# GNN product and token sums in three rounded passes, one six-column power a pair, maximum and subtraction over two banks

## What was changed

All of it lies in the middle stage, but for the split of W1 ahead of it.

- x is split into a high and a low fp32r part (ACT copies, DVE subtracts), and x times W1 becomes three fp32r passes. W1 is split once.
- y and w are split the same way, with the copies (yH, wH) on ACT and the subtractions (yL, wL) on POOL; the token sums become three fp32r passes, and come one step later (lag 9).
- The three powers of a pair (two columns each) become one of six columns, on values of three different pairs. The shift of the second norm moves from two POOL instructions to one on DVE.
- PSUM is declared as four pairs of banks. The maximum and the subtraction of the logits each read both banks of a pair in one instruction.
- The order of steps on each engine is rearranged.

```diff
-        bank = [ctx.enter_context(nc.psum_tensor(f"bank{i}", [P, 512], F32)) for i in range(8)]
+        banks = [ctx.enter_context(nc.psum_tensor(f"banks{i}", [P, 2, 512], F32)) for i in range(4)]
+        bank = [banks[i // 2][:, i % 2, :] for i in range(8)]
...
-        W1 = sb("W1", [P, KC, D])
+        W1H = sb("W1H", [P, KC, D], F32R)
+        W1L = sb("W1L", [P, KC, D], F32R)
...
                 def part_high():
+                    v.tensor_copy(W1H[:, :, :], w1[:, :, :])
                     then(v.tensor_copy(CH[:, :, :], c_f[:, :, :]))
                 def part_low():
+                    v.tensor_tensor(W1L[:, :, :], w1[:, :, :], W1H[:, :, :].bitcast(F32), ALU.subtract)
...
-            BX, BY, BZ, BL, BW, BS = 0, 1, 2, 3, 5, 6
+            BX, BY, BL, BZ, BW, BS = 0, 1, 2, 4, 5, 6
             U = 8
-            LAG = 8
+            LAG = 9
...
+                    s, r2, r4, gslot, t0 = at_pair(turn, j, 0)
+                    if inside(s, PAIRS + 4):
+                        if inside(s, PAIRS):
+                            pool.wait_ge(aggr1, s + 1)
+                        if inside(s - 4, PAIRS):
+                            pool.wait_ge(aggr2, s - 3)
                         gate(pool)
-                        pool.tensor_scalar(var2[:, r2, :], mv2[:, r2, :, 1], LN_EPS, 1.0, ALU.add,
-                                           ALU.mult).then_inc(var2_ready, 1)
-                        at_least(pool, y_ready, n - 3)
-                        pool.wait_ge(var2_ready, n + 1)
-                        pool.tensor_tensor(root2[:, r4, :], var2[:, r2, :], minus_half[:, 0:2],
-                                           ALU.pow).then_inc(pow2_ready, 1)
-                        pool.wait_ge(pow2_ready, n + 1)
+                        pool.tensor_scalar(squares[:, r2, 0:4].rearrange("p (a t) -> p a t", a=2), mv[:, r2, :, :, 1],
+                                           LN_EPS, 1.0, ALU.add, ALU.mult).then_inc(var_ready, 1)
+                    if inside(s - 2, PAIRS):
+                        pool.wait_ge(norm2_ready, s - 1)
                         gate(pool)
-                        for t in range(2):
-                            last = pool.tensor_scalar(shift2[:, r4, t:t + 1], mv2[:, r2, t, 0:1],
-                                                      root2[:, r4, t:t + 1], -1.0, ALU.mult, ALU.mult)
-                        last.then_inc(root2_ready, 1)
-                    n, r2, r4, gslot, t0 = at_pair(turn, j, 1)
-                    if inside(n, PAIRS):
-                        pool.wait_ge(norm2_ready, n + 1)
-                        gate(pool)
-                        pool.tensor_scalar(norm2c[:, r2, :], norm2[:, r2, :], NORM_EPS * NORM_EPS, 1.0, ALU.max,
+                        pool.tensor_scalar(squares[:, r2, 4:6], norm2[:, r2, :], NORM_EPS * NORM_EPS, 1.0, ALU.max,
                                            ALU.mult).then_inc(norm2c_ready, 1)
-                        at_least(pool, unit_ready, n - 3)
-                        pool.wait_ge(norm2c_ready, n + 1)
-                        pool.tensor_tensor(rootn[:, r4, :], norm2c[:, r2, :], minus_half[:, 0:2],
-                                           ALU.pow).then_inc(rootn_ready, 1)
+                    n, r2, r4, gslot, t0 = at_pair(turn, j, 6)
+                    if inside(n, PAIRS):
+                        at_least(pool, sums_in, n - 3)
+                        pool.wait_ge(yH_ready, n + 1)
+                        pool.tensor_tensor(yL[:, r4, :, 0:D], y[:, r2, :, 0:D], yH[:, r4, :, 0:D].bitcast(F32),
+                                           ALU.subtract).then_inc(yL_ready, 1)
+                    s, r2, r4, gslot, t0 = at_pair(turn, j, 0)
+                    if inside(s, PAIRS + 4):
+                        at_least(pool, z_ready, s - 3 if inside(s - 4, PAIRS) else 0)
+                        at_least(pool, unit_ready, s - 5)
+                        at_least(pool, y_ready, s - 7)
+                        if inside(s - 2, PAIRS):
+                            pool.wait_ge(norm2c_ready, s - 1)
+                        pool.wait_ge(var_ready, s + 1)
+                        pool.tensor_tensor(roots[:, r4, :], squares[:, r2, :], minus_half[:, :],
+                                           ALU.pow).then_inc(pow_ready, 1)
+                    n, r2, r4, gslot, t0 = at_pair(turn, j, 8)
+                    if inside(n, PAIRS):
+                        at_least(pool, sums_in, n - 1)
+                        pool.wait_ge(wH_ready, n + 1)
+                        pool.tensor_tensor(wL[:, r2, :], w[:, r2, :], wH[:, r2, :].bitcast(F32),
+                                           ALU.subtract).then_inc(wL_ready, 1)
...
-                        at_least(pool, sums_in, n - 1)
+                        at_least(pool, w_turned, 2 * n - 2)
+                        at_least(pool, wL_ready, n - 1)
...
+                    n, r2, r4, gslot, t0 = at_pair(turn, j, 5)
+                    if inside(n, PAIRS):
+                        at_least(v, y_ready, n - 1)
+                        v.wait_ge(pow_ready, n + 5)
+                        v.scalar_tensor_tensor(shift2[:, r2, :], mv[:, (j - 5) % 2, 1, :, 0], -1.0,
+                                               roots[:, r4, 2:4], ALU.mult, ALU.mult).then_inc(shift2_ready, 1)
...
+                    n, r2, r4, gslot, t0 = at_pair(turn, j, 6)
+                    if inside(n, PAIRS):
+                        at_least(v, shifted, n)
+                        v.wait_ge(logits_done, 2 * n + 2)
+                        v.reduce_max(top[:, :], heads(banks[BL // 2].rearrange("p t n -> p (t n)")),
+                                     AX).then_inc(top_ready, 1)
...
-                    shift(1)
+                        at_least(v, z_done, n - 1)
+                        v.wait_ge(xTH_ready, n + 1)
+                        v.tensor_tensor(xTL[:, r2, :], bank[BX][:, :], xTH[:, r2, :].bitcast(F32),
+                                        ALU.subtract).then_inc(xTL_ready, 1)
+                    n, r2, r4, gslot, t0 = at_pair(turn, j, 6)
+                    if inside(n, PAIRS):
+                        at_least(v, w_ready, n - 1)
+                        v.wait_ge(top_ready, n + 1)
+                        v.tensor_tensor(heads(e[:, r2, :]), heads(banks[BL // 2].rearrange("p t n -> p (t n)")),
+                                        top[:, :].unsqueeze(2).to_broadcast([P, 2 * HEADS, SLICES]),
+                                        ALU.subtract).then_inc(shifted, 1)
...
-                        act.wait_ge(shifted, 2 * n + 2)
+                        act.wait_ge(shifted, n + 1)
                         act.activation(e[:, r2, :], e[:, r2, :], ACT.Exp).then_inc(exp_ready, 1)
+                    n, r2, r4, gslot, t0 = at_pair(turn, j, 6)
+                    if inside(n, PAIRS):
+                        at_least(act, sums_in, n - 3)
+                        act.wait_ge(y_ready, n + 1)
+                        act.activation(yH[:, r4, :, 0:D], y[:, r2, :, 0:D], ACT.Copy).then_inc(yH_ready, 1)
                     n, r2, r4, gslot, t0 = at_pair(turn, j, 5)
                     if inside(n, PAIRS):
-                        at_least(act, sums_in, n - 3)
-                        act.wait_ge(root2_ready, n + 1)
+                        at_least(act, y_turned, n - 1)
+                        at_least(act, yL_ready, n - 1)
+                        act.wait_ge(shift2_ready, n + 1)
                         for t in range(2):
-                            last = act.activation(y[:, r4, t, 0:D], x1[:, gslot, t0 + t, :], ACT.Identity,
-                                                  bias=shift2[:, r4, t:t + 1], scale=root2[:, r4, t:t + 1])
+                            last = act.activation(y[:, r2, t, 0:D], x1[:, gslot, t0 + t, :], ACT.Identity,
+                                                  bias=shift2[:, r2, t:t + 1], scale=roots[:, r4, 2 + t:3 + t])
                         last.then_inc(y_ready, 1)
+                    n, r2, r4, gslot, t0 = at_pair(turn, j, 8)
+                    if inside(n, PAIRS):
+                        at_least(act, sums_in, n - 1)
+                        act.wait_ge(w_ready, n + 1)
+                        act.activation(wH[:, r2, :], w[:, r2, :], ACT.Copy).then_inc(wH_ready, 1)
+                    n, r2, r4, gslot, t0 = at_pair(turn, j, 0)
+                    if inside(n, PAIRS):
+                        at_least(act, z_done, n - 1)
+                        act.wait_ge(x_turned, n + 1)
+                        act.activation(xTH[:, r2, :], bank[BX][:, :], ACT.Copy).then_inc(xTH_ready, 1)
...
+                    def token_sums(t):
+                        n, r2, r4, gslot, t0 = at_pair(turn, j, 9)
+                        if inside(n, PAIRS):
+                            rows = LAST_ROWS if isinstance(n, int) and n >= PAIRS - 2 else P
+                            if t == 0:
+                                pe.wait_ge(yL_ready, n + 1)
+                                pe.wait_ge(wL_ready, n + 1)
```

(133 more changed lines are left out.)

135 lines of the change are left out of this document (35 added, 100 removed).

## The computation

```python
# x: 50000 x 256; 12500 edges; 8 heads x 64 slices; LN is a layer norm without weights
neigh_mean = segment_sum(LN(x)[src], dst) / max(deg, 1)
h   = relu(concat(LN(x), neigh_mean) @ W + b)                 # 50000 x 256
x1  = x + h / max(norm(h), 1e-12)
y   = LN(x1)
w   = softmax(((y @ W_x + b_x) @ W_slice + b_slice) / temp)    # per head over 64 slices: 50000 x 512
tok = (y @ W_fx + b_fx)^T w, per head, divided by the sums of w
out = x1 + ((attention of tok over the slices)^T w) @ W_out + b_out
```

## Baseline

| what | value |
|---|---|
| time, median of 3 | 2908.37 us (2905.61 to 2909.89) |
| the profiled execution | 2908.16 us, its span 2906.1 us |
| TensorE (PE) busy | 2767.5 us, 95% |
| VectorE (DVE) / ScalarE (ACT) / GpSimd (POOL) busy | 1950.6 / 1620.8 / 1474.7 us |
| first weight load of L1027, two pairs running | at 1000.57 us and at 1010.28 us |
| L877, w on POOL, 128x1024 | 1905 ns each |
| L962, copy of 128x512 on ACT | 597 ns each |
| L1253, copy of 128x2048 to fp32r on ACT | 1916 ns each |
| L1173 to L1175, third stage, fp32r, 256 columns | 281 ns each in the records |

### Profiler output for the unedited kernel

The page is one execution under the profiler, slowest core; times in us unless marked ns, Lnnn a source line. Parts: engine busy times, 40 slices in busy tenths (PEclk is TensorE's granted clock), DMA queues, the critical chain, the costliest instruction groups (busy, mean ns, idle before and its releaser), DMA issues. The chain is left out here.

```text
span 2906.1 us, 53745 instructions
## 1 busy us (share of the span) xinstructions
PE 2767.5 (95%) x14786; PEld 2151.8 (74%) x14787; DVE 1950.6 (67%) x4677; ACT 1620.8 (56%) x3240; POOL 1474.7 (51%) x2228
## 2 busy tenths in 40 slices
PE   4888679999999999999999999999999889999999
PEld 3666557777777777777777777777777589999999
DVE  3666457777777777777777777777777556666665
ACT  1455456666666666666666666666666323333332
POOL 2887656666666666666666666666666200000000
PEclk9999879999999999999999999999999889999999
DMA  6992323333333333333333333333332469999996
GB/s 235 346 354 89 105 79 142 131 144 123 144 130 142 125 144 130 135 132 140 135 131 136 134 140 128 139 130 144 123 144 99 195 238 364 369 367 370 368 369 258
DMA packets 152834, 541.57 MB, mean 186 GB/s; under 512 B 18579, under 2 KB 20544, under 8 KB 152788
## 3 DMA queue, kind: packets, MB, share of 16 engines
q1 hardware_dynamic: 140576, 514.70, 47.3%
q0 software_dynamic: 9408, 24.25, 2.6%
q10 hardware_dynamic: 2804, 2.07, 0.3%
HBM read 272.84 MB, written 269.57 MB: 187 GB/s over the span
## 5 line engine op out<-in xcount | busy, mean ns | idle before, releaser
L1067 PE MATMUL bank<-w,y 128*128 128x512 f32 x1568 | 737.8, 593 | 0.0
L906 DVE SCALAR_TENSOR_TENSOR z<-bank,root,ns 128x256 f32<-128x256 f32 x392 | 171.7, 479 | 447.0 <-PE bank L1077 425.8
L1173 PE MATMUL bank<-ML,wTH 128*128 128x256 f32 x1568 | 441.2, 281 | 7.9 <-DVE wTL L1230 7.9
L1174 PE MATMUL bank<-MH,wTL 128*128 128x256 f32 x1568 | 441.0, 281 | 0.0
L1175 PE MATMUL bank<-MH,wTH 128*128 128x256 f32 x1568 | 440.9, 281 | 0.0
L1067 PEld LDWEIGHTS bank<-w,y 128*128 128x128 f32 x1568 | 267.3, 190 | 187.4 <-issue 187.4
L1253 ACT ACTIVATE wTH<-wTg 128x2048 fp32r<-128x2048 f32 x98 | 187.7, 1916 | 384.6 <-PE bank L1175 384.6
L1077 PEld LDWEIGHTS bank<-W,xT 128*128 128x128 f32 x1568 | 301.4, 193 | 135.8 <-issue 102.8
L1077 PE MATMUL bank<-W,xT 128*128 128x256 f32 x1568 | 377.9, 385 | 11.8 <-ACT xT L984 11.8
L877 POOL TENSOR_TENSOR w<-e,erec 128x1024 f32<-128x1024 f32 x196 | 373.3, 1905 | 15.0 <-DVE erec L944 15.0
L1027 PE MATMUL bank<-CL,yTH 128*128 128x512 f32 x784 | 365.0, 466 | 4.5 <-DVE yTL L948 4.5
(11 more groups left out here) (185 smaller groups left out, 5492.6 us busy)
## 6 DMA issues: line engine op xcount, KB each, us to landing
wT_s<-wT SPq DMA_DIRECT2D x196, 512.0 KB, 3.0
wTg<-wT_s SPq DMA_DIRECT2D x98, 1024.0 KB, 7.1
nbr<-fill SPq DMA_DIRECT2D x98, 512.0 KB
ns<-nbr SPq DMA_DIRECT2D x98, 512.0 KB, 4.9
x_s<-x SPq DMA_DIRECT2D x98, 512.0 KB, 2.7
x1g<-x_s SPq DMA_DIRECT2D x98, 512.0 KB, 8.9
xs<-in_x SPq DMA_DIRECT2D x97, 512.0 KB, 4.0
out_x<-res SPq DMA_DIRECT2D x97, 512.0 KB, 5.7
```

Of the source, the lines that this page charges most:

```text
L1067: last = pe.matmul(bank[BS + k][:, :], y[0:rows, r4, t, at], w[0:rows, r2, t * HG:(t + 1) * HG], start=False, stop=end)
L1173: pe.matmul(to, wTH[:, r, at], ML[:, k, :], start=(k == 0), stop=False)
L1174: pe.matmul(to, wTL[:, r, at], MH[:, k, :], start=False, stop=False)
```

## Timing with the edit

Run time went down by 6.7%.

The changed kernel takes 2710.93 us (median of 4 runs, 2707.89 to 2715.47), against 2906.99 us for the kernel before (median of 4). The ratio is 0.9327, 95% interval 0.931 to 0.9343: 196 us less. The forecast was 2775 us, and at least 2725 us.

The account below looks back on a forecast made before the run. TensorE was taken to bound the middle stage. From 9.71 to 9.0 us a pair, 0.7 us times 196 pairs saves 137 us, less about 5 us for a longer fill: 2775 us, between 2725 and 2860 us.

Parts of the forecast that it names:

- TensorE bounds the middle stage before the change.: Middle stage: TensorE is busy through all 971 us in which 100 pairs pass, 9.71 us a pair.
- Token sums 3.44 to 2.80 us, product 1.72 to 1.45 us, 8.8 us a pair.: TensorE, middle stage: twelve fp32r instructions replace eight f32 ones in each, so it needs about 0.9 us less a pair.
- POOL gets 8.0 to 9.0 us of work, by what a six-column power costs.: POOL, middle stage, a pair: 8.0 us if six columns cost what two do, 9.0 us if cost goes by the column.
- ACT gets 8.15 us of work and DVE 7.7 us.: Middle stage, a pair: two added copies on ACT; on DVE a subtraction and short shift added, two fixed parts saved.
- Waits between such full engines take part of the gain, so 9.0 us a pair.: Middle stage: POOL comes level with TensorE, and waits raise the pair from 8.8 to 9.0 us.
- One longer fill of the pipeline, 5 us more.: Filling of the middle stage's pipeline: about 5 us lost once, taken off the 137 us gain.
- The way to slower, 2945 us, by a ring of POOL, DVE and ACT.: Middle stage: power costs by the column, POOL waits a further microsecond, 9.9 us a pair; slower by over 0.2%: 0.07.

## Review

### Why the prediction failed on the size

The kernel went from 2907.0 to 2710.9 us, and the main cause is TensorE's shorter instruction list in the middle stage: token sums and GNN product in three rounded passes take 0.97 us less a pair, and in the middle of the stage a pair went from 9.71 to 8.74 us. With TensorE's old f32 instructions put into the changed kernel, all the rest left as changed, a pair took 9.70 us again and the kernel 2889.4 us, 178 us above the changed one. Of these the sums hold 117 us and the product 62 us (with the sums alone put back: 2827.5 us).

- **TensorE bounds the middle stage before the change.** Right. It was busy for 971 of 971 us, and its list alone moved the pace.
- **Token sums 3.44 to 2.80 us, product 1.72 to 1.45 us, 8.8 us a pair.** Nearly right. The product's passes had been priced at 0.121 us from a stretch of the third stage in which the granted clock was 0.96; at the middle stage's 1.00 twelve took 1.41 us. TensorE needs 8.74 us. The Trainium skill, FP8 and Floating Point Precision, TensorE Precision Notes, says that true fp32 takes four passes through the array; the trace comes near, with 0.86 us for an f32 matmul of 512 columns (two instructions 0.43 us apart), 3.7 times the 0.23 us of an fp32r one.
- **POOL gets 8.0 to 9.0 us of work, by what a six-column power costs.** It fell in between: the power takes 1.33 us, POOL is busy for 8.50 us, and its list end to end takes 8.74 us. By chance that is TensorE's time too. The upper figure was added up wrongly: a cost by the column would give back both saved powers of 0.7 us, 8.0 plus 1.4 and so 9.4 us, and with three powers of two columns POOL's list did take 9.40 us.
- **ACT gets 8.15 us of work and DVE 7.7 us.** Near: 7.82 us on ACT, and on DVE 8.33 us, of which 0.67 us went away when the shift of two columns was written so that it does not wait for POOL (7.65 us).
- **Waits between such full engines take part of the gain, so 9.0 us a pair.** This is the step that failed. TensorE and POOL both ran their lists without a wait. Being level cost nothing. DVE and ACT, which stand between them, had room: 7.65 us of work on DVE without that wait and 7.82 us on ACT, of 8.74 us; that this room is what kept the two lists free of waits is argued, not tested. Between the first w and the third stage the kernel gained 177 us where 137 us had been forecast: this is 40 of the 67 us by which the forecast lay above the profiled execution (2707.9 us). Being wrong here alone would not have left the range: the forecast's own 8.8 us a pair and its longer fill, without any waits, make 2735 us. The next step took the time below 2725 us.
- **One longer fill of the pipeline, 5 us more.** This failed too, in sign; the 5 us came from no row. From the stage's first transpose to the first w it took 39.6 us and not 56.2 us, 16.6 us less in place of 5 us more: another 22 of the 67 us. The rest, 6 us, is a third stage that was shorter in the profiled execution, on which the forecast had nothing. With TensorE's old instructions in the new order the kernel was still 14 us under the kernel before (ratio 0.9944, 0.9923 to 0.9964). The old order made POOL wait 3.3 us for DVE in four filling steps; that the new order is what shortened the fill is argued, not tested.
- **The way to slower, 2945 us, by a ring of POOL, DVE and ACT.** It did not come, and its condition was not met: six columns cost 1.33 us and not 2.1 us. Even with three powers of two columns, 2.0 us in all, the kernel took 2836.1 us. A ring of another kind, of POOL's w, DVE's shift and statistics and the rest of POOL's list, appeared when half of POOL's yL was left out: 9.44 us a pair and 2837.6 us. With a shift that does not wait for POOL the same kernel took 2708.7 us.

What the other parts of the change are worth hangs on the swap. The merged power is needed to keep most of its gain: with three powers of two columns POOL's list takes 9.40 us and the kernel 2836.1 us, so 125 of the 196 us are gone. The maximum and subtraction over two banks are worth nothing measurable: one bank at a time gave 2711.3 us. DVE had room for the 0.29 us.

That TensorE and POOL are both at their limit in the changed kernel took three runs. A pass of the sums left out alone: 2710.2 us. Half of yL left out, with a shift that does not wait for POOL: 2708.7 us. Both: 2604.3 us. Still open are the 6 us by which the third stage was shorter in the profiled execution, and which of the reordered steps shortened the fill. Neither merge did: the first w came 41.9 us after the stage's start with three powers, and 39.9 us with the maximum and the subtraction one bank at a time.

### What to carry to other kernels

Price a swap of instructions on the full engine from the distance between starts at the clock of that very stage, and then price the longest other list end to end, gaps included; the pace is the greater of the two, and a further loss to waits should be forecast only where a ring can be named: here two full engines side by side lost nothing, and the one loss to waits that came had a ring that can be read from the trace. When two engines are level, relieving either one does nothing and relieving both does: an experiment on one alone would call the other the only cause. A merge that saves little on an engine with slack can be what keeps a gain elsewhere, so look at what the engine's list would be without it.

### What the runs showed of the hardware

- **A tiny DVE instruction can last as long as a POOL instruction.** The two-column shift with two inputs in SBUF took 0.14 us at 393.65 us, when POOL had ended its x at 392.43 us and started nothing new, 1.05 us on average beside POOL's x, and 1.85 us beside POOL's w; with one SBUF stream and a scalar the two that replace it took 0.21 us each. The Trainium skill, SBUF — State Buffer, Who interferes with whom, says that a DVE instruction with two SBUF inputs contends with a GpSimd instruction that reads SBUF, and that the second to start blocks until the first ends; the trace agrees, with the shift ending at 4.91 us and POOL's x at 4.88 us after 1000 us. The busy time of DVE holds such waits: of its 8.33 us a pair 0.67 us went away with the other shift, and the time did not move.

The changed kernel's timeline, while the pipeline fills and in the middle of the stage:

```profile
391.12 1.31 POOL L880 TENSOR_TENSOR x<-unit,xs 128x512 f32<-128x512 f32 x1
...
393.65 0.14 DVE L914 SCALAR_TENSOR_TENSOR shift<-mv,roots 128x2 f32<-128x2 f32 x1
...
1003.60 1.28 POOL L880 TENSOR_TENSOR x<-unit,xs 128x512 f32<-128x512 f32 x1
...
1003.88 1.03 DVE L914 SCALAR_TENSOR_TENSOR shift<-mv,roots 128x2 f32<-128x2 f32 x1
```

- **That wait can close a ring.** Less work on POOL moved the shift beside a longer POOL instruction, and the kernel became 4.7% slower (2837.6 against 2710.9 us); with the other shift it took 2708.7 us.
- **The power on POOL has a fixed part.** 0.70 us for two columns and 1.33 us for six make 0.16 us a column and 0.38 us besides, if the cost between them is a straight line.
- **POOL's busy time reads low.** With 8.50 us busy in 8.74 us it had no slack; seven instructions a pair leave gaps of some 0.1 us before the short ones.
